# Transposing the cross-attention context inside the narrow keys' stage instead of in a stage of its own

**Trace summary.** How to read it: one execution, slowest core, us unless ns; L and a number is a source line. 1 busy time by engine, 2 the same in 40 slices (tenths; PEclk the granted TensorE clock), 3 DMA queues, 4 the chain that set the end, 5 groups by cost and what they waited for, 6 DMA issues and landing times. The chain is left out here.

```text
span 3661.8 us, 58646 instructions
## 1 busy us (share of the span) xinstructions
PE 3201.9 (87%) x19164; PEld 2307.4 (63%) x19164; DVE 2203.8 (60%) x3943; ACT 1841.9 (50%) x3711; POOL 290.5 (8%) x280
## 2 busy tenths in 40 slices
PE   3357999999558878876699999999999999999995
PEld 2242333333235534543589999998999999999995
DVE  3667888888246656654355555555555555555554
ACT  2224777777336645652244444444444444444442
POOL 0030000000023303310000000000000000000000
PEclk7577999999769898998699999999999999999997
DMA  3043211111400000000100000000000000000000
GB/s 87 13 159 96 52 47 49 48 47 43 25 15 1 0 21 1 1 6 3 42 1 0 10 0 9 1 0 10 0 9 0 0 9 0 9 0 0 0 0 14
DMA packets 148953, 75.54 MB, mean 21 GB/s; under 512 B 101026, under 2 KB 139580, under 8 KB 148860
## 3 DMA queue, kind: packets, MB, share of 16 engines
q1 hardware_dynamic: 148860, 74.36, 7.9%
HBM read 52.77 MB, written 21.17 MB: 20 GB/s over the span
## 5 line engine op out<-in xcount | busy, mean ns | idle before, releaser
L743 PE MATMUL banks<-L_xattn_heads_pT,L_xattn_heads_context 128*128 128x256 f32 (+1 forms) x3328 | 823.3, 380 | 0.0
L743 PEld LDWEIGHTS banks<-L_xattn_heads_pT,L_xattn_heads_context 128*128 128x128 f32 (+1 forms) x3328 | 593.3, 190 | 59.6
L813 ACT ACTIVATE L_xattn_heads_pT<-banks 128x512 f32<-128x512 f32 x512 | 305.0, 596 | 635.4 <-PE banks L730 635.4
L1396 DVE TENSOR_REDUCE L_xattn_heads_peaks<-banks 128x1 f32<-128x802 f32 x512 | 502.4, 990 | 78.4 <-PE banks L1266 70.7
L1374 ACT ACTIVATE L_xattn_heads_probsT<-banks 128x512 f32<-128x512 f32 (+1 forms) x832 | 457.8, 595 | 144.2 <-PE banks L1304 142.4
L730 PE MATMUL banks<-ident,L_xattn_heads_probs 128*128 128x128 f32 (+1 forms) x3328 | 489.0, 273 | 1.9 <-ACT L_xattn_heads_pT L813 0.9
L730 PEld LDWEIGHTS banks<-ident,L_xattn_heads_probs 128*128 128x128 f32 (+1 forms) x3328 | 402.8, 141 | 47.2 <-issue 1.8
L807 DVE COPY L_xattn_heads_pT<-banks 128x512 f32<-128x512 f32 (+1 forms) x512 | 250.1, 488 | 297.7 <-PE banks L730 296.9
L857 DVE TENSOR_REDUCE L_xattn_heads_peak<-banks 128x1 f32<-128x802 f32 x256 | 254.3, 993 | 248.4 <-PE banks L718 248.4
L713 PE MATMUL banks<-L_xattn_heads_chi,L_xattn_heads_qhi 128*128 128x402 f32 x1024 | 386.4, 377 | 5.6 <-ACT L_xattn_heads_probs L820 2.3
L714 PE MATMUL banks<-L_xattn_heads_clo,L_xattn_heads_qhi 128*128 128x402 f32 x1024 | 354.2, 346 | 0.0
(11 more groups left out here) (369 smaller groups left out, 3917.7 us busy)
## 6 DMA issues: line engine op xcount, KB each, us to landing
L_xattn_keys<-L_xattn_kv_parts SPq DMA_DIRECT2D x24, 400.2 KB, 3.6
L_xattn_kstack<-L_xattn_keys SPq DMA_DIRECT2D x64, 150.1 KB
L_xattn_values<-L_xattn_kv_values SPq DMA_DIRECT2D x8, 936.0 KB, 4.4
L_xattn_values<-L_xattn_values SPq DMA_DIRECT2D x32, 234.0 KB
L_xattn_kstack<-L_xattn_keys SPq DMA_DIRECT2D x64, 100.1 KB
context_raw<-in_ctx_dram SPq DMA_DIRECT2D x8, 768.0 KB
L_xattn_heads_context<-in_ctx_dram SPq DMA_DIRECT2D x8, 768.0 KB
L_xattn_kstack<-L_xattn_keys SPq DMA_DIRECT2D x64, 50.0 KB
```

The source lines that it names most:

```text
L743: ins = pe.matmul(mix, kv[slot][0:rows, t, :], pT[k][0:rows, t, :], start=(t == 0), stop=(t == KT - 1))
L813: return act.activation(o, i, ACT.Copy)
L1396: dve.tensor_reduce(peaks[parity][:, 2 * q + i, c % 2:c % 2 + 1], half[c % 2][:, :, 0:WINDOW_KEYS], AX.XY, ALU.max).then_inc(chunk_taken, 1)
```

**Old kernel.**

- median of three runs: 3653.02 us (3648.87 to 3663.07)
- the profiled execution: 3663.54 us, span 3661.8 us
- PE busy: 3201.9 us (87%)
- DVE busy: 2203.8 us (60%)
- ACT busy: 1841.9 us (50%)
- POOL busy: 290.5 us (8%)
- DMA: 75.54 MB, mean 21 GB/s

**Reference program.**

```python
def _L0_xattn_ref(q, k, v, w_q, b_q, w_k, b_k, w_v, b_v, w_0, b_0):
    ...
    qh = split_heads(q @ w_q + b_q)
    kh = split_heads(k @ w_k + b_k)
    vh = split_heads(v @ w_v + b_v)
    scores = jnp.einsum('bhsd,bhtd->bhst', qh, kh) / np.sqrt(dk).astype(jnp.float32)
    dists = jax.nn.softmax(scores, axis=-1)
    attn = jnp.einsum('bhst,bhtd->bhsd', dists, vh)
    ...

x = x + _L0_attn_ref(_layernorm(x, axis=-1), ...)
x = x + _L0_xattn_ref(_layernorm(x, axis=-1), ctx_1024, ctx_1024, ...)
```

**Patch.** The context stage is gone. A `ContextRing` holds its two raw buffers; the first two batches are loaded during the narrow queries' stage, each later one in the narrow keys' stage once the transposes of the batch two before it are done. In the narrow keys' stage TensorE transposes batch b into one half of PSUM (four banks), ScalarE copies all four banks to `contextT`, the keys of b go to the other half, and the values of b go to the half that the transposes have left. With the next batch the halves change places. ScalarE's first keys copy now waits for the first of the four key matmuls alone. The clearing of the next stage's buffers goes from VectorE to GpSimd.

```diff
-        narrow_keys(nc, g, d, name, kd, vd, dh, quads)
+        with ExitStack() as keys_ctx:
+            context = ContextRing(Stage(nc, keys_ctx, g.sems, name + "_context"))
+            narrow_queries(nc, g, d, name, qd, scale, context)
+            narrow_keys(nc, g, d, name, kd, vd, dh, quads, context)
...
+class ContextRing:
+    def __init__(self, s):
+        self.raw = [s.sb(f"raw{i}", [P, KT, P]) for i in range(2)]
+        self.loaded = [s.sem(f"raw_loaded{i}") for i in range(2)]
+
+    def load(self, sp, d, b):
+        load_context(sp, d, b, self.raw[b % 2], self.loaded[b % 2])
...
+            for b in range(2):
+                context.load(sp, d, b)
...
             for b in range(BATCHES):
                 k = b % 2
+                if b + 2 < BATCHES:
+                    sp.wait_ge(ctx_transposed, (b + 1) * len(GROUPS))
+                    context.load(sp, d, b + 2)
                 sp.wait_ge(v_ready, b + 1)
...
                 pool.tensor_tensor(rest[k][:, :], keys[k][:, :], parts[k][:, 0, :], ALU.subtract)\
                     .then_inc(rest_ready, 1)
+                if b < QUADS:
+                    quads.clear(pool, b)
...
-                if b < QUADS:
-                    quads.clear(dve, b)
...
-                act.wait_ge(k_product, b + 1)
+                for j, (t0, n) in enumerate(GROUPS):
+                    cols = min(n * P, KEYS - t0 * P)
+                    act.wait_ge(ctx_transposed, b * len(GROUPS) + j + 1)
+                    act.activation(g.ctxT[:, b, t0 * P:t0 * P + cols], half(b)[:, j * BANK:j * BANK + cols], ACT.Copy)\
+                        .then_inc(ctx_copied, 1)
+                kps, vps = half(b + 1), half(b)
+                act.wait_ge(k_product, 2 * b + 1)
                 wait(act, rest_ready, b - 1)
-                act.activation(keys[k][:, 0:401], ps[:, 0:401], ACT.Identity, bias=bk[:, 0:1])
+                act.activation(keys[k][:, 0:401], kps[:, 0:401], ACT.Identity, bias=bk[:, 0:1])
+                act.wait_ge(k_product, 2 * b + 2)
...
             for b in range(BATCHES):
+                pe.wait_ge(context.loaded[b % 2], 32 * (b // 2 + 1))
                 wait(pe, k_ready, b)
+                for j, (t0, n) in enumerate(GROUPS):
+                    for i in range(n):
+                        rows = P if t0 + i < whole else TAIL
+                        last = pe.transpose(half(b)[:, j * BANK + i * P:j * BANK + i * P + rows],
+                                            context.raw[b % 2][0:rows, t0 + i, :], g.ident[0:rows, 0:rows])
+                    last.then_inc(ctx_transposed, 1)
+                wait(pe, v_ready, b)
                 for i, (c, w) in enumerate(SPLIT):
-                    last = pe.matmul(ps[:, i * BANK:i * BANK + w], wk[:, :], g.ctxT[:, b, c:c + w], start=True, stop=True)
-                last.then_inc(k_product, 1)
-                wait(pe, v_ready, b)
+                    pe.wait_ge(ctx_copied, b * len(GROUPS) + i + 1)
+                    last = pe.matmul(half(b + 1)[:, i * BANK:i * BANK + w], wk[:, :], g.ctxT[:, b, c:c + w],
+                                     start=True, stop=True)
+                    if i in (0, len(SPLIT) - 1):
+                        last.then_inc(k_product, 1)
...
-        stages = [load_stage, context_stage, scan_stage,
+        stages = [load_stage, scan_stage,
```

More of the change, by code:

```diff
@@ L349, in load_context @@
     sp.dma_start(dst[0:TAIL, KT - 1, :], c[whole:KEYS, :]).then_inc(loaded, 16)
[L352 to L397, removed]
 def transpose_tokens(g, pe, src, base, done):
@@ L929, in narrow_cross_stage @@
     vd = nc.dram_tensor(name + "_values", (BATCHES, P, KT * HEADS * (dh + 1)), F32, kind="Internal").ap()
-    narrow_queries(nc, g, d, name, qd, scale)
     with ExitStack() as ctx:
@@ L996, in load_ordered_bias, with narrow_queries @@
                      allow_slow_non_contiguous=True).then_inc(loaded, 16)
-def narrow_queries(nc, g, d, name, qd, scale):
+def narrow_queries(nc, g, d, name, qd, scale, context):
     with ExitStack() as ctx:
@@ L1068, in _, with narrow_keys @@
             last.then_inc(q_product, 1)
-def narrow_keys(nc, g, d, name, kd, vd, dh, quads):
+def narrow_keys(nc, g, d, name, kd, vd, dh, quads, context):
     with ExitStack() as ctx:
@@ L1085, in narrow_keys @@
         loaded, ones_made = s.sem("loaded"), s.sem("ones_made")
+        ctx_transposed, ctx_copied = s.sem("ctx_transposed"), s.sem("ctx_copied")
         k_product, k_ready, high_ready = s.sem("k_product"), s.sem("k_ready"), s.sem("high_ready")
@@ L1091, in narrow_keys, with half @@
         ps = g.ps
-        V = 4 * BANK
         whole = KT - 1
+        def half(i):
+            return ps[:, (i % 2) * 4 * BANK:(i % 2 + 1) * 4 * BANK]
         w_ordered = s.sem("w_ordered")
@@ L1158, in _ @@
                 k = b % 2
-                act.wait_ge(k_product, b + 1)
+                for j, (t0, n) in enumerate(GROUPS):
[5 more added lines that the diff above has]
+                act.wait_ge(k_product, 2 * b + 1)
                 wait(act, rest_ready, b - 1)
-                act.activation(keys[k][:, 0:401], ps[:, 0:401], ACT.Identity, bias=bk[:, 0:1])
+                act.activation(keys[k][:, 0:401], kps[:, 0:401], ACT.Identity, bias=bk[:, 0:1])
+                act.wait_ge(k_product, 2 * b + 2)
                 act.activation(keys[k][:, 401:KEYS].rearrange("p (a n) -> p a n", n=400),
-                               ps[:, BANK:4 * BANK].rearrange("p (a n) -> p a n", n=BANK)[:, :, 0:400], ACT.Identity,
+                               kps[:, BANK:4 * BANK].rearrange("p (a n) -> p a n", n=BANK)[:, :, 0:400], ACT.Identity,
                                bias=bk[:, 0:1]).then_inc(k_ready, 1)
@@ L1167, in _ @@
                 act.activation(values[k][:, 0:whole, :, 0:dh],
-                               ps[:, V:V + whole * P].rearrange("p (t h e) -> p t h e", h=HEADS, e=dh), ACT.Copy)
+                               vps[:, 0:whole * P].rearrange("p (t h e) -> p t h e", h=HEADS, e=dh), ACT.Copy)
                 act.activation(values[k][0:TAIL, whole, :, 0:dh],
-                               ps[0:TAIL, V + whole * P:V + KT * P].rearrange("p (h e) -> p h e", e=dh), ACT.Copy)\
+                               vps[0:TAIL, whole * P:KT * P].rearrange("p (h e) -> p h e", e=dh), ACT.Copy)\
                     .then_inc(v_ready, 1)
@@ L1177, in _ @@
             for b in range(BATCHES):
+                pe.wait_ge(context.loaded[b % 2], 32 * (b // 2 + 1))
                 wait(pe, k_ready, b)
-                for i, (c, w) in enumerate(SPLIT):
-                    last = pe.matmul(ps[:, i * BANK:i * BANK + w], wk[:, :], g.ctxT[:, b, c:c + w], start=True, stop=True)
-                last.then_inc(k_product, 1)
-                wait(pe, v_ready, b)
+                for j, (t0, n) in enumerate(GROUPS):
[5 more added lines that the diff above has]
+                wait(pe, v_ready, b)
+                for i, (c, w) in enumerate(SPLIT):
+                    pe.wait_ge(ctx_copied, b * len(GROUPS) + i + 1)
[3 more added lines that the diff above has]
+                        last.then_inc(k_product, 1)
                 for t in range(KT):
                     rows = P if t < whole else TAIL
-                    last = pe.matmul(ps[0:rows, V + t * P:V + (t + 1) * P], g.ctxT[:, b, t * P:t * P + rows], wv[:, :],
+                    last = pe.matmul(half(b)[0:rows, t * P:(t + 1) * P], g.ctxT[:, b, t * P:t * P + rows], wv[:, :],
                                      start=True, stop=True)
```

**Effect.** Run time stayed within half a per cent, down by 0.4%.

The changed kernel took 3641.6 us (median of 12 runs, 3639.96 to 3644.79); the kernel before took 3657.9 us in runs beside it (12 runs, 3648.87 to 3663.07). The ratio is 0.996 with an interval of 0.9951 to 0.9968: faster by 16.3 us, 0.4%.

A forecast was written before the change was run, and what follows sets the result against it. The context stage stood alone on the path, and VectorE bounded the old keys' stage, with TensorE just at that cycle after the change. 3653.0 - 37.4 + 9 gave about 3625 us, 8 in 10 between 3612 and 3643.

The forecast's parts named there:

- the sum's last one: Whole kernel: 3653.0 us less 37.4 for the context stage plus 9 given back makes about 3625 us.
- gave 9 us back in the keys' stage: Narrow keys' stage: the transposes and copies moved in cost 9 us in all.
- The removed stage: Context stage, alone on the path from 8.0 to 45.4 us: removing it starts the scan 37.4 us earlier.
- the cycle of a batch would hardly move: Narrow keys' stage: the steady cycle of 10.4 us a batch should hardly shrink; TensorE may pass it a little.
- moving the clearing of the next stage's buffers off VectorE would win nothing: Narrow keys' stage: the clears (0.48 and 2.73 us) only filled VectorE's 2.95 us wait for the parts' store.
- the 4 us set down for the first batch: Narrow keys' stage, first batch: its transposes and copies add 4 us.
- 0.6 us a batch: Narrow keys' stage, batches after the first: each adds 0.6 us, part of the 9 us in all.
- What holds the cycle: Narrow keys' stage: VectorE bounded the old cycle; with the transposes TensorE comes to about 10.6 us a batch, just at it.
- That DMA time: Narrow keys' stage: DMA grows from 5.5 by 3.1 to 8.6 us a batch, which still fits, stores landing somewhat later.
- The way to the other side: Narrow keys' stage: serial chain of some 16 us a batch gives back 45 us, kernel about 3661 us; no separate chance.
- The base: Whole kernel before the change: the sum starts from 3653.0 us.

**Where the prediction failed and where it held.**

**The step that failed is the sum's last one: it ended where the heads begin.** It took 37.4 us for the removed context stage, gave 9 us back in the keys' stage, and let every stage behind keep its length. The heads' stage did not keep it: 729.3 us against 717.1 (to the end of the output product). That is the main cause of the small gain, 16.3 us where 28.4 were forecast. The change puts 12 more instructions on ScalarE ahead of the heads. The heads' stage runs six batches as one loop, and ScalarE's code of that loop came to lie so that each of the five jumps back waited 2.1 to 2.4 us, and five 8 KB code packets were loaded in every repeat (67 packets on the DMA queue that carries these instructions, instead of 42). With 48 instructions of filler ahead of the loop, which add work and leave the computation as it is, the heads took 716.9 us, the packets went back to 42, and the kernel took 3628.65 us instead of 3641.6. With 16 instructions of filler and without the change, the kernel before showed the same wait, the same 67 packets and 726.1 us in the heads. With 12 in the changed kernel they stayed, at 726.1 us.

The Trainium skill, "Runtime: NRT & Kernel Launch", section "Instruction fetch mechanics", has a rule for this: a taken branch whose target isn't in the engine's current window of two code pages forces a DMA fetch of the target page before execution can go on. The trace agrees, with 1.97 to 2.44 us of standing still at the jumps back of the four kernels that show the wait, and code packets starting there. The page gives refills in blocks of 16 KiB; the packets at ScalarE's jumps hold 8 KB here.

**The removed stage was right.** The scan was to begin 37.4 us earlier and began 37.0 us earlier. The context stage ran alone, with nothing under it, so all of its time was on the path.

**The keys' stage gave back 4.4 us, not 9.** Two assumptions under that term were right: the cycle of a batch would hardly move (10.4 to 10.7 us), and moving the clearing of the next stage's buffers off VectorE would win nothing, since it only filled a wait. With the clears put back on VectorE the stage took 108.70 us, the same. The mis-sized part is the 4 us set down for the first batch: its keys reached VectorE 12.7 us after the stage's start, and 13.1 before the change. The transposes took over the time at TensorE's lower clock (granted 0.50) that the first key matmuls had spent there before, and these took 2.9 us instead of 5.7. The other part, 0.6 us a batch, was near: from the first batch to the last the seven cycles took 71.4 us against 66.1, 0.8 us more each. Of the four profiles of the changed stage three took 108.7 to 109.4 us and one 111.8, so these sizes carry some 3 us.

What holds the cycle was seen wrongly, without harm to the sum. TensorE was put at 10.6 us a batch, just at the cycle, and was busy 33.27 / 4 = 8.3; it waited 9.4 us in four batches for context loads, which the prediction had only as DMA time that fits. That DMA time was put at 8.6 us a batch and came to 0.84 x 10.7 = 9.0.

**The way to the other side did not happen.** TensorE, waiting at each handover, was to lose its granted clock and make a chain of 16 us a batch. The granted clock of the middle batches was 0.88 in the kernel before and 0.88 after, and a batch took 10.7 us.

**The base was low.** The sum started from 3653.0 us, the median of three runs; twelve runs beside the changed kernel gave 3657.9. That puts the forecast time 4.9 us too low. That 3641.6 us still lies between 3612 and 3643 is partly luck: the 12.2 us of the heads and the 4.9 of the base were offset in part by the 4.6 us that the keys' stage did not give back.

What stays open: the kernel with 16 instructions of filler and without the change lost 9.0 us in the heads but 2.6 in the median, and with 12 the changed kernel gained 8.3 us in the median while its heads still waited. The loss in the heads' stage is shown; why other stages of the same source differ by several us between these kernels is not. In the local attention the granted clock differs with the length (379.0 us at 0.91, 385.7 at 0.89), and what sets it is open.

**What to carry to other kernels.**

A stage that has the path to itself and waits for its own loads can be worth nearly its whole length when its work is laid under a later stage that has waits: here 37.0 us were won and 4.4 given back. After an edit, compare the length of every stage, those with untouched source too: here a loop's jump back started to wait because the code ahead of it had grown by a dozen instructions. The signs were a gap once per repeat at the jump, put down to "issue" or to another engine's matmul, and a higher packet count on the instruction queue. Instructions without effect ahead of the loop tested it, and their number mattered: 48 removed the wait, 12 did not.

**What the runs showed of the hardware that was not expected.**

- ScalarE's loop of 286 recorded instructions ran without any code load where its jump back was the 566th or the 626th recorded instruction (counted from 0), and loaded five 8 KB packets at every repeat where it was the 578th, 582nd or 590th.
- One wait cost differently by position: the heads' stretch grew by 12.2 us with the jump as the 578th instruction (729.3 and 729.4 us in two kernels) and by 9.0 us as the 582nd and as the 590th, each against the kernel before.
- Work put in front of a stage's first matmuls cost nothing: 2.7 us of transposes at a granted clock of 0.50, then the key matmuls in 2.9 us at 0.96, against 5.7 us for the key matmuls alone at 0.50.
- The scan stage, whose 43 VectorE and 96 TensorE instructions are the same in all kernels, took 107.1, 104.9 and 101.5 us in three profiles (before, after, before with 16 filler instructions), with TensorE busy 42.57, 40.81 and 35.91 us at a mean granted clock of 0.59, 0.73 and 0.65. Single profiles thus differ by several us in a stage that neither the change nor the filler touches.
